# Key sums over the normalised input in place of a V projection, in a linear-attention and MLP kernel

## The diff under test

V is no longer made. The gather product multiplies phi(K) by the normalised rows n1 themselves (before gain and bias, 256 columns and a column of ones), so that its sums are phi(K) transposed times n1, in two PSUM banks. At the end of a sequence these sums get gain and bias of the first layer norm, are turned, and are multiplied once by wv; a mask then leaves the head blocks. K is made two tiles (256 rows) at a time, and its relu stays in PSUM. The low part of the input split moves from GpSimd to VectorE. exp and relu of Q move to the next chunk. The projection of the ln2 bias moves from the start to chunk 8. The stages of chunk 0 ahead of phase 2 are spread over chunks 9 to 15 (sums turned in 9, attention in 10 and 11, turned in 12, output in 13, second norm turned in 15); the second half of phase 1 is written out instead of looped, and the last part of the attention of chunk 1 and the sums of sequence 1 move into the first body of phase 2. The split of the second-phase weights is in 8 slices, not 6.

```diff
-KVW = P + 1
+KVW = D + 1
+PT = TT // 2
...
-    SLICES = PAIRS - 2
+    SLICES = PAIRS // 2
...
-            def low1(c, p):
-                wait(g, s["hi1"], c + 1)
-
-                wait(g, s["q_ready"], c)
-                nc.gpsimd.tensor_tensor(n_lo[p], a1, n_hi[p].bitcast(F32), ALU.subtract).then_inc(s["lo1"], 1)
...
-            def k_tile(c, j):
...
-                act(e_k[j % 2], pb[:, 0:D], ACT.Exp)
-                act(relu_k[j % 2], pb[:, 0:D], ACT.Relu).then_inc(s["exp_k"], 1)
-                a.wait_ge(s["kv_done"], t + 1)
-                act(v_one[j].rearrange("p (k n) -> p k n", k=KT)[:, :, 0:P],
-                    pb[:, D:2 * D].rearrange("p (k n) -> p k n", k=KT), ACT.Copy).then_inc(s["kv_tile_read"], 1)
+            def k_pair(c, h):
+
+                n = c * 2 + h
+                pb = bank(PP + h)
+                a.wait_ge(s["k_pair"], n + 1)
+                a.wait_ge(s["phi_k_done"], n + 1)
+                act(e_k[h], pb, ACT.Exp)
+                act(pb, pb, ACT.Relu).then_inc(s["exp_k"], 1)
...
-                wait(v, s["n1_turned"], c)
+                wait(v, s["kv_done"], c * 2)
...
+            def low1(c, p):
+                v.wait_ge(s["hi1"], c + 1)
+                ve.tensor_tensor(n_lo[p], a1, n_hi[p].bitcast(F32), ALU.subtract).then_inc(s["lo1"], 1)
+
+            def phi_key(c, h):
+                n = c * 2 + h
+                v.wait_ge(s["exp_k"], n + 1)
+                v.wait_ge(s["kv_done"], n + 1)
+
+                ve.scalar_tensor_tensor(out=phi_k[h], in0=e_k[h], scalar=1.0, in1=bank(PP + h),
                                         op0=ALU.min, op1=ALU.add).then_inc(s["phi_k_done"], 1)
...
+            def key_sums(seq):
...
+                for k in range(KT):
+                    i = ve.tensor_tensor(g3[:, k], bank(KV + k)[:, 0:D], gb_rows[:, 0:D], ALU.mult)
...
+                for k in range(KT):
+                    i = ve.scalar_tensor_tensor(out=g3[:, k], in0=gb_rows[:, D:2 * D], scalar=bank(KV + k)[:, D:KVW], in1=g3[:, k],
+                                                op0=ALU.mult, op1=ALU.add)
+                i.then_inc(s["g_sums"], 1)
...
             def pair(it):
                 for p in range(2):
                     c = it * 2 + p
+                    if is_chunk(c, PER_SEQ + 2):
+                        finalize(0, TP + 1)
+                    if within(c + 2):
+                        stats1(c + 2, p, it + 1)
                     phi_key(c, 0)
...
                     if within(c + 1):
                         high1(c + 1, 1 - p)
                     phi_key(c, 1)
...
+                    if past(c, 1):
+                        phi_query(c - 1)
+                    if within(c + 1):
+                        low1(c + 1, 1 - p)
...
                     if within(c + 2):
                         norm1(c + 2, p)
...
+            low_h(0)
+            key_sums(1)
+            attend(1, 0)
+            attend(1, 1)
+            phi_query(CHUNKS - 1)
...
-                def kv_tile(c, p, j):
...
+                def key_pair(c, p, h):
+                    n = c * 2 + h
+                    if h == 0:
                         pe.wait_ge(s["hi1"], c + 1)
                         pe.wait_ge(s["lo1"], c + 1)
...
+                    pe.wait_ge(s["phi_k_done"], n + 1)
+                    for r in range(2):
+                        cols = slice((2 * h + r) * P, (2 * h + r + 1) * P)
+                        terms = []
+                        for k in range(KT):
+                            hi, lo = fm(n_hi[p])[:, k, cols], fm(n_lo[p])[:, k, cols]
+                            terms += [(hi, wkh[:, k]), (lo, wkh[:, k])]
+                            if not exact:
+                                terms.append((hi, wkl[:, k]))
+                        i = products(bank(PP + h)[:, r * D:(r + 1) * D], terms, True)
+                    i.then_inc(s["k_pair"], 1)
+
+                def gather(c, p, h):
...
+                    pe.wait_ge(s["phi_k_done"], n + 3)
+                    for r in range(2):
+                        for k in range(KT):
+                            i = mm(bank(KV + k)[:, 0:KVW], phi_k[h][:, r * D + k * P:r * D + (k + 1) * P],
+                                   tm1(n1[p])[:, 2 * h + r], start=first and r == 0)
                     i.then_inc(s["kv_done"], 1)
...
+            def blocks(seq, b):
+
+                pe.wait_ge(s["g_copied"], seq + 1)
+                pe.wait_ge(loaded["wv"], 16)
+                for k in range(KT):
+                    i = products(bank(b)[:, k * P:(k + 1) * P],
+                                 [(g2[:, f * D + k * P:f * D + (k + 1) * P], fm(wv_raw[:, :])[:, f, k * P:(k + 1) * P]) for f in range(KT)],
+                                 True)
+                i.then_inc(s["kv_tile2"], 1)
...
-            project_bias()
-            pe.wait_ge(s["h_bias_ready"], 1)
             pe.wait_ge(s["cb_copied"], 1)
+            pe.wait_ge(s["ones_made"], 1)
```

More of the change, by code:

```diff
@@ L125, in build @@
         x1 = [take(CE) for _ in range(2)]
-        n1 = take(CE)
+        take(CE)
         a1 = take(CE)
         e_q, relu_q = take(CE), take(CE)
[L129 to L132, removed]
+        e_k = [take(PT * D) for _ in range(2)]
+        phi_k = [take(PT * D) for _ in range(2)]
+        n1 = [n1_even[:, :], take(TT * KVW)]
+        take(SLOTS * 2 * (P + 1) - TT * KVW)
         w_raw = take(W2ND)
         take = carve(f_arena)
-        x2 = [take(CE) for _ in range(2)]
         take(CE)
+        x2_odd = take(CE)
+        x2 = [take(CE), x2_odd]
         xz, xp, xb, ot = (take(CE) for _ in range(4))
@@ L188, in build @@
         s = {n: sem(n) for n in names}
-        loaded = {n: sem("loaded_" + n) for n in "wq wk wv wo cb w1 w2 ln scb bias".split()}
+        loaded = {n: sem("loaded_" + n) for n in "wq wk wv wo cb w1 w2 ln gb scb bias".split()}
         x2_loaded = [sem(f"loaded_x2_{p}") for p in range(2)]
@@ L237, in _, with load1 @@
                          w2.rearrange("(k p) n -> p k n", p=P)).then_inc(loaded["w2"], 16)
-            with sp.Fori(1, PAIRS) as it:
+            def load1(it):
                 for p in range(2):
@@ L242, in _ @@
                     sp.dma_start(x1[p], x_v[bass.ds(it * 2 + p, 1)].rearrange("a p n -> (a p) n")).then_inc(x1_loaded[p], 16)
+            with sp.Fori(1, PER_SEQ // 2) as it:
+                load1(it)
             def load(c, p):
@@ L389, in pair @@
                     c = it * 2 + p
[L390 to L394, removed]
+                    if within(c + 2):
+                        power1(c + 2, p)
+                    if is_chunk(c, PER_SEQ + 3):
                         g.wait_ge(s["w_hi_done"], SLICES)
@@ L397, in pair @@
                         first_norm(0, 0, 0)
-                    if is_chunk(c, CHUNKS - 2):
+                    if is_chunk(c, PER_SEQ + 5):
                         power(0, u2, r2, mv2, "mv2_ready", "u2_ready", "pow2")
-            power1(2, 0)
-            with g.Fori(0, PAIRS - 2) as it:
+            with g.Fori(0, PER_SEQ // 2) as it:
                 pair(it)
-            pair(PAIRS - 2)
-            pair(PAIRS - 1)
+            for it in range(PER_SEQ // 2, PAIRS):
+                pair(it)
             first_norm(1, 1, 0)
@@ L523, in pair @@
                     c = it * 2 + p
-                    k_tile(c, 0)
+                    if past(c, 1):
+                        q_exps(c - 1)
+                    k_pair(c, 0)
                     if within(c + 1):
                         gain1(c + 1)
[L527 to L535, removed]
                     if is_chunk(c, CHUNKS - 1):
                         high_h(0)
-                    q_chunk(c)
-            a.wait_ge(s["ones_made"], 1)
-            with a.Fori(0, PAIRS - 2) as it:
+                    k_pair(c, 1)
+                    if past(c, 1):
+                        q_relus(c - 1)
+                    if is_chunk(c, PER_SEQ):
+                        a.wait_ge(s["h_bias_turned"], 1)
+                        act(h_bias[:, :], bank(TP)[:, 0:MT], ACT.Copy, scale=1.0 / STEP).then_inc(s["h_bias_ready"], 1)
+                    if is_chunk(c, PER_SEQ + 1):
+                        copy_phi(0)
+                    if is_chunk(c, PER_SEQ + 4):
+                        high(0, "attn_turned", SB2, "s_hi_a")
+                    if is_chunk(c, PER_SEQ + 5):
+                        copy_phi(1)
+            pair(0)
+            with a.Fori(1, PER_SEQ // 2) as it:
                 pair(it)
-            pair(PAIRS - 2)
-            pair(PAIRS - 1)
+            for it in range(PER_SEQ // 2, PAIRS):
+                pair(it)
+            q_exps(CHUNKS - 1)
+            q_relus(CHUNKS - 1)
             act(table_out[:, :], table_in[:, :], ACT.Gelu_apprx_tanh)
-            a.wait_ge(s["h_bias_ready"], 1)
             def quantise(c, m):
@@ L813, in body @@
                     low(i - 1, SA, "s_hi_c", "s_lo_c")
+                if is_chunk(i, 0):
+                    finalize(1, SA + 1)
                 if nxt:
```

(126 more changed lines are left out.)

215 lines of the change are left out of this document (95 added, 120 removed).

## The program it belongs to

```python
# x: (2, 4096, 256); 16 heads of 16; D_FF 1024
def _layernorm(x, g, b): ...            # eps 1e-5
def _lookup_act(x):                     # gelu on a grid of step 0.1, 256 levels
    ...
def _linear_attention(x, wq, wk, wv, wo):
    q, k, v = x @ wq, x @ wk, x @ wv    # each split into 16 heads
    phi_q, phi_k = elu(q) + 1.0, elu(k) + 1.0
    kv = einsum('bshd,bshe->bhde', phi_k, v)
    z = sum(phi_k, axis=1)
    num = einsum('bshd,bhde->bshe', phi_q, kv)
    den = einsum('bshd,bhd->bsh', phi_q, z)[..., None] + 1e-06
    return (num / den).reshape(B, S, D) @ wo

def attn(x):
    x = x + _linear_attention(_layernorm(x, ln1_g, ln1_b), wq, wk, wv, wo)
    return x + _lookup_act(_layernorm(x, ln2_g, ln2_b) @ w1) @ w2

x = x + attn(_layernorm(x))
x = x + (_layernorm(x) @ CB.T * (SCB / 127.0) + bias)
```

## The kernel as it stood

| what | value |
|---|---|
| time, median of 3 | 613.63 us (611.93 to 613.82) |
| profiled execution | 617.22 us, its span 615.5 us |
| busy over the span | PE 582.9 (95%), DVE 469.2 (76%), ACT 411.4 (67%), POOL 382.2 (62%) |
| granted TensorE clock, 10 to 20 and 20 to 30 us | 0.64 and 0.51 |
| granted TensorE clock, 30 to 200 us | 1.00 |
| first quantise of phase 2 (L553) | starts at 203.4 us |
| one phi(K) tile on VectorE (L673), min/median/max | 394/422/2606 ns, x64 |
| GpSimd's subtraction (L304), mean | 2602 ns, x15 |

### Profiler output for the unedited kernel

The page is one execution under the profiler, slowest core; times in us unless marked ns, Lnnn a source line. Parts: engine busy times, 40 slices in busy tenths (PEclk is TensorE's granted clock), DMA queues, the critical chain, the costliest instruction groups (busy, mean ns, idle before and its releaser), DMA issues.

```text
span 615.5 us, 12217 instructions
## 1 busy us (share of the span) xinstructions
PE 582.9 (95%) x3838; PEld 519.2 (84%) x3838; DVE 469.2 (76%) x1076; ACT 411.4 (67%) x767; POOL 382.2 (62%) x337
## 2 busy tenths in 40 slices
PE   6999999999998989999999999999999999999894
PEld 6887787778887879898999988989989899998784
DVE  5589888988777357878778787777787877878645
ACT  2277675767657658677687686866867768768660
POOL 3554647474443256777757768677677775776662
PEclk9599999999999799999999999999999999999998
DMA  8212120212110101101011011010110101100001
GB/s 287 73 36 68 34 68 34 68 34 70 35 35 19 36 1 35 68 0 68 34 34 68 0 69 48 22 68 0 68 68 0 68 34 34 68 1 36 35 1 70
DMA packets 11128, 29.16 MB, mean 47 GB/s; under 512 B 2016, under 2 KB 4576, under 8 KB 11104
## 3 DMA queue, kind: packets, MB, share of 16 engines
q1 hardware_dynamic: 9472, 28.32, 13.2%
q10 hardware_dynamic: 1632, 0.53, 0.5%
HBM read 20.45 MB, written 8.39 MB: 47 GB/s over the span
## 4 chain that ended last, share of the span: by engine, by line
PE 74%; DVE 10%; issue 7%; ACT 4%; POOL 3%; DMA 1%; DVEq 0%; ACTq 0%; POOLq 0%; SPq 0%
PE psum L929 66%; PE psum L947 8%; DVE f_arena L673 2%; POOL f32r_arena L350 2%; DVE bn_stats L631 2%; DVE f_arena L658 1%; DVE scale_shift L648 1%; ACT f_arena L564 1%; ACT grid_index L553 1%; ACT f32r_arena L566 1%; DMA f_arena<-in_L_attn_x_dram 1%; ACT f_arena L486 1%; DVE w_lo L842 0%; DVE f_arena L908 0%; DVE mean_var L638 0%
## 5 line engine op out<-in xcount | busy, mean ns | idle before, releaser
L929 PE MATMUL psum<-w_hi,f32r_arena 128*128 128x256 f32 x1280 | 178.6, 286 | 4.3 <-POOL f32r_arena L350 3.2
L929 PEld LDWEIGHTS psum<-w_hi,f32r_arena 128*128 128x128 f32 x1280 | 165.8, 191 | 14.8 <-issue 7.9
L929 PE MATMUL psum<-f32r_arena,w_hi 128*128 128x512 f32 x512 | 142.0, 409 | 4.3 <-issue 3.7
L350 POOL TENSOR_TENSOR f32r_arena<-f_arena,f32r_arena 128x512 fp32r<-128x512 f32 x64 | 82.7, 1293 | 90.3 <-DVE f_arena L745 54.4
L553 ACT ACTIVATE grid_index<-psum,w_bias_in_steps 128x512 int8<-128x512 f32 x128 | 87.1, 680 | 75.4 <-PE psum L929 75.4
L929 PE MATMUL psum<-f32r_arena 128*128 128x512 f32 (+1 forms) x512 | 120.6, 378 | 2.6 <-issue 1.5
L929 PEld LDWEIGHTS psum<-f32r_arena,w_hi 128*128 128x128 f32 x512 | 89.8, 191 | 23.3 <-ACT grid_index L553 5.6
L929 PEld LDWEIGHTS psum<-f32r_arena 128*128 128x128 f32 x512 | 83.2, 190 | 14.9 <-issue 3.1
L564 ACT ACTIVATE f_arena<-grid_index 128x512 f32<-128x512 int8 x128 | 81.0, 633 | 18.7 <-POOL f32r_arena L350 10.4
L566 ACT ACTIVATE f32r_arena<-grid_index 128x512 fp32r<-128x512 int8 x128 | 79.3, 620 | 0.0
L947 PE MATMUL psum<-ident,f_arena 128*128 128x128 f32 x504 | 67.9, 279 | 4.8 <-DVE f_arena L658 3.4
(11 more groups left out here) (96 smaller groups left out, 933.9 us busy)
## 6 DMA issues: line engine op xcount, KB each, us to landing
f_arena<-in_L_attn_x_dram SPq DMA_DIRECT2D x32, 512.0 KB, 3.3
out_dram<-f_arena SPq DMA_DIRECT2D x15, 512.0 KB, 2.6
f_arena<-in_L_attn_w_dram SPq DMA_DIRECT2D x2, 1024.0 KB, 10.8
out_dram<-f_arena SPq DMA_DIRECT2D x2, 256.0 KB, 2.7
phi_q<-in_L_attn_wk_dram ACTq DMA_DIRECT2D x1, 256.0 KB, 4.8
phi_q<-in_L_attn_wv_dram ACTq DMA_DIRECT2D x1, 256.0 KB, 5.3
phi_q<-in_L_attn_wq_dram SPq DMA_DIRECT2D x1, 256.0 KB, 5.7
phi_q<-in_L_ffn_CB_dram SPq DMA_DIRECT2D x1, 256.0 KB, 7.6
```

Source lines behind the costliest of these rows:

```text
L350: nc.gpsimd.tensor_tensor(t_lo[m % SLOTS], tf[m % 2], t_hi[m % SLOTS].bitcast(F32), ALU.subtract).then_inc(s["t_lo_p"], 1)
L929: return nc.tensor.matmul(out_, lhs, rhs, start=start, stop=stop, skip_group_check=True)
```

## A guess before measuring

VectorE was taken as phase 1's bound. Loop -6, added VectorE work +3, start -4, projection in chunk 8 +1 sum to -6; spreading chunk 0's attention gains about 1: 613.6 - 7 = 606.6, predicted 606.5 us, range 596 to 613.

## Measured

The edit saved 1.7% of the run time.

The changed kernel takes 603.14 us (median of 4, 601.43 to 604.11) against 613.45 us beside it: ratio 0.9834, 95% interval 0.9805 to 0.9862, about 10.3 us less. The forecast was 606.5 us. One thing said of the change above has to be put right: the weights of phase 2 are split in 4 slices of 1152 columns (before, 6 of 768), all of them within chunks 0 to 7, not in 8.

The account below looks back on a forecast made before the run.

Parts of the forecast that it names:

- VectorE is the bound: Phase 1 loop: VectorE sets the pace with about 9.2 us of work per chunk, leaving only about 1 us.
- None of V's products and copies sets the pace: Phase 1: TensorE's need falls from 8.5 to 7.7 us per chunk, ScalarE loses four 401 ns copies; neither sets the pace.
- 0.4 us less per chunk, 6 us in all: Phase 1, 16 chunks: key map saves 1.6 us, the subtraction adds about 1.2; with waits about 0.4 us less per chunk.
- At the start 4 us: Start: the 6.63 us bias projection leaves the path, but loads of w1 and w2 still hold ScalarE; 4 us gained.
- The projection comes back in chunk 8 for about 1 us: Chunk 8: the ln2 bias projection returns at the full clock and costs about 1 us.
- The stall into phase 2, 3.73 us, stays: Passage from phase 1 to phase 2: the 3.73 us stall is unchanged.
- 2.5 us more VectorE work per sequence: VectorE gets key sums, a copy and finalising: 5 us in all, 2 of them where it waited anyway.
- The fear that the serial chain and the written-out half would cost 12 us: Unrolled second half of phase 1 plus chain key sums, turn, projection, blocks: 12 us, time 619; slower by over 0.3%: 0.12.

## Review

### Why the prediction was right, and which steps of it missed

The kernel was forecast to go from 613.6 to 606.5 us and went from 613.45 to 603.14 us. Its first phase works 16 chunks of rows, two to a pair.

**The main cause: a GpSimd subtraction had been stopping VectorE once per chunk.** The change moves the subtraction that makes the low part of the normalised input from GpSimd to VectorE. With that move alone, V still projected, the kernel took 603.1 us (ratio to the kernel before 0.9826); the whole change took 603.14 us (0.9834). Before, 12 of the 64 key tiles of 128x256, at most one in a chunk, took 1.2 to 2.6 us where the median is 422 ns, each beside GpSimd's subtraction; after the move alone the longest took 428 ns, and a pair of chunks went from 20.2 to 18.6 us. That it is the neighbour and not a late result is shown by a kernel with the subtraction on VectorE and an idle one of the same shape on GpSimd, whose output nobody reads: a tile took 2616 ns again, a pair 21.7 us, the kernel 623.06 us. The prediction had this mechanism, and put it at 0.4 us per chunk net, where the move alone gave 0.8.

The Trainium skill says it too: "GPSIMD Engine Reference", section 8, Key points, has GpSimd share its SBUF interfaces with VectorE and contend with VectorE instructions that have two SBUF inputs. The traces agree: with the subtraction on GpSimd in the changed kernel, the Q map (two SBUF inputs) took up to 3010 ns against 1211 at the least, while the key map with one operand in PSUM stayed within 654 to 691 ns, also the two times that it started during a subtraction (687 and 691 ns).

That the move alone gives the whole 10 us does not mean that the rest of the change does nothing. In the profiles, next to the kernel with the move alone, the changed kernel gains 5.3 us up to the first key product, 1.6 us in chunks 0 to 7 and 5.9 us from chunk 9 to phase 2, and loses 8.6 us in chunk 8 and 7.9 us in the first body of phase 2. These nearly cancel. With the subtraction alone put back on GpSimd the changed kernel took 607.46 us (0.9893, 0.9823 to 0.9964) and a pair of chunks 19.5 us instead of 18.4.

**"VectorE is the bound."** Right for the loop of phase 1: it was 44.85 of 50 us busy before and 47.43 after, and what relieved it moved the time, with TensorE's work unchanged.

**"None of V's products and copies sets the pace."** Right for the pace before: with V kept and only the subtraction moved a pair went from 20.2 to 18.6 us; with V gone as well it took 18.4. Without the move, however, dropping V is worth more, 19.5 us against 20.2. VectorE was held up for as long there (about 2.0 us per chunk against 1.8), but it waited less for the other engines: from 45 to 100 us it was idle for 1.7 us against 5.4. Which of the removed products and copies it had waited for no run took apart. In total the parts do not add up: the change without the move measured 0.9893, the move without the rest 0.9826, both together 0.9834 and not their product of 0.972.

**"0.4 us less per chunk, 6 us in all."** The direction was right, the size half of what came. The loop went from 10.1 to 9.2 us per chunk. The saving on the key map was forecast at 1.6 us and the operation taken over at 1.2; they measured 3.28 - 1.35 = 1.9 and 1.24. The larger slip is in the sum: 9.2 us of VectorE work, less 1.6, plus 1.2, is 8.8 us, and the forecast wrote 9.5. The trace has 47.43 / 50 x 9.2 = 8.7. VectorE's idle time per chunk fell as well, from about 1.0 to 0.5 us.

**"At the start 4 us."** The first key product came 8.4 us earlier (26.11 to 17.75 us). The projection of the ln2 bias through w1, cut to a single product in the kernel before, gave 5.7 us of start and 4.6 us of time (609.49 us). The clock moves this mark too: with the subtraction alone moved the first key product came 3.0 us earlier, at 23.09 us, as the clock was at full for 3.4 us within the same projection. The loads of w1 and w2 were expected to limit the gain; they held ScalarE only until 19.45 us, and its first exp of K came at 20.52 us against 28.72.

**"The projection comes back in chunk 8 for about 1 us."** This is the step that failed most. With the projection cut to one product the changed kernel took 597.36 us in place of 603.14 (ratio 0.9721 against 0.9834), so it cost about 6 us, and from VectorE's Q map of chunk 7 to that of chunk 8 it was 11.9 us in place of 17.5. Two things were missing. The first is its length and place: its 32 products take 3.7 to 4.0 us where the clock is at full for most of them (two other profiles), not 1, and they stand ahead of both gathers of the chunk, which VectorE's next normalisation has to wait for, so VectorE stood idle for 7.44 us; the prediction took TensorE's slack over the chunk for slack at that place. The second is the clock, which the prediction took to be at full: it was at half for 10.2 us from 98.7 us. In a kernel that had the whole projection but only 3.4 us at half clock there, the same stretch took 13.9 us. So the projection itself is worth about 2 us and the longer time at half clock about 3.6.

**"The stall into phase 2, 3.73 us, stays."** It did not: 1.05 us are left. In the kernels with the second half of phase 1 written out it was between 0.93 and 1.52 us, in the looped ones between 3.73 and 3.86. No run took this apart, so its cause is open.

**"2.5 us more VectorE work per sequence."** This work was not weighed by itself in any run. What told was the order of the first body of phase 2, which lost 7.2 us: from its first product to the first residual of chunk 1 it took 18.7 us against 11.5. VectorE stood 6.16 us waiting for the turned sums with the residual queued behind their copy. With the copy put behind the residual about 2 us came back (601.09 us, ratio 0.9775, an interval that overlaps the change's). The remaining 5 were only read, not tried: the turning of chunk 1's attention moved behind the first down product, so TensorE waited 2.44 us for its low part. The clock explains none of it: this body had more time at half clock before (6.8 us from about 200 us) than after (3.4 us).

In sum, the total came near the forecast because errors cancelled: the start and the loops gave more than was counted, and chunk 8 and the first body gave some 14 us of it back. The fear that the serial chain and the written-out half would cost 12 us came true for the chain alone, with 7.2 us in the first body of phase 2. The written-out chunks 9 to 15 took 10.1 us less than before, the stall into phase 2 included, and the other loss was the bias projection with the clock, which the fear did not name. That the total lies 3.4 us from the forecast is in part luck.

### What to carry to other kernels

When the mean of a VectorE operation is well over its median, look for GpSimd's instruction beside the longest ones before counting engine work: the helper engine's "free" time may be taken from the bound engine, and the test is to move the operation, or to add an idle one. An operation that reads one operand from PSUM took its usual time here. A total that equals that of one part alone doesn't show that the other parts do nothing; compare marks of the two profiles, and the time at half clock in each. When one-off work is moved into a loop's chunk, look at who waits behind it at that very place, not at the engine's mean slack, and on an in-order engine put a copy that waits late behind the work that the next stage needs.

### What the runs showed of the hardware that was not expected

- The hold takes no account of size: a VectorE operation on 128x8 elements with two SBUF inputs stood for 2350 ns (median 186) beside GpSimd's 1024-element subtraction. It works both ways: where the Q map had started first (64.54 us) it took its usual 1.21 us, and the subtraction took 3.12 us instead of 2.35.
- GpSimd's power of 8 elements, 1.6 to 2.7 us long, held nothing up: the Q map beside it, from 112.39 us in the kernel before, took 1.22 us. Nor were 28 key tiles held up that started while it ran (410 to 428 ns).
- Not only operations with two SBUF inputs were held up: in the kernel before one normalisation tile, with one such input of 128x256, took 1351 ns (395 at the least) beside GpSimd's subtraction of the output weights at 20.7 us, and ended 0.15 us after it.
- An idle operation on an engine with two thirds of its time free (14.88 of 50 us busy) made the kernel 20 us slower (603.1 to 623.06 us).
- The clock halved inside phase 1 in the changed kernel for 10.2 us, and in the variants of it for 3.4 to 6.8 us near the same place, with gaps on TensorE of under 1 us around it; the kernels with V projected did not show it there.
